# A Mamba and mixture-of-experts layer on one core: another PSUM bank for the transposed input, and a new order of all five instruction streams

### Which function is being tuned?

```python
x = x + _layernorm(_L0_attn_ref(_layernorm(x), ...))   # selective scan (Mamba)
x = x + _layernorm(_L0_ffn_ref(_layernorm(x), ...))    # mixture of experts

# selective scan: D_INNER = 256 channels, D_STATE = 16, D_CONV = 4, DT_RANK = 64
xi, z = jnp.split(x @ W_in, 2, axis=-1)
xc = silu(conv(xi, conv_w) + conv_b)                   # depthwise, causal, 4 taps
dt_r, Bp, Cp = jnp.split(xc @ W_x, [64, 80], axis=-1)
dt = softplus(dt_r @ W_dt + b_dt)
h = exp(dt * A) * h + dt * Bp * xc                     # for every token, channel and state
y = sum over the states of h * Cp
out = ((y + xc * D) * silu(z)) @ W_out

# experts: 8 of width 176, the two best of each token, and a shared one of width 352
logits = xf @ gate_w.T; scores = softmax(logits); top 2, weights normalised to 1
eo = (silu(xf @ wg[e]) * (xf @ wu[e])) @ wd[e]         # for every expert
y = sum over e of wdense[:, e] * eo + (silu(xf @ swg) * (xf @ swu)) @ swd
```

### What does the change do?

`home` decides the PSUM bank of each product. The transposed normalised input of a batch (`transpose_xn`, copied out by `take_xnT`) used misc and now uses the bank of the up products; what it computes is the same. For this bank map the streams of SyncE, GpSimd, ScalarE, VectorE and TensorE have all been given a new order, and the loop now covers i = 1 to 4 with items i to i + 3, where it covered i = 2 to 5 with items i - 2 to i + 2. The work is the same, and so are the helpers. Shown are the bank map, the starts of the openings, and the whole iterations of SyncE and ScalarE; "..." stands for what is left out.

```diff
@@ -154,7 +154,7 @@
         bank = {"misc": misc_bank[:], "g": g_ps[:], "u": u_ps[:], "f": f_ps[:].rearrange("p q m -> p (q m)"),
                 "y": y_ps[:].rearrange("p q m -> p (q m)"), "s0": s_ps[:, 0], "s1": s_ps[:, 1], "s2": s_ps[:, 2]}
         second_half = {"yT": "s1", "o": "s0", "x1T": "s2", "lg": "s1", "wf": "s1", "f": "y"}
-        whole = {"f": "f", "x1T": "g"}
+        whole = {"f": "f", "x1T": "g", "xnT": "u"}
 
         def home(stage, i, h=None):
 
@@ -319,32 +319,33 @@
             def opening():
-                load_x(1); store_bc(0); load_c(0, 0); load_b(0, 0); load_b(0, 1); load_c(0, 1); load_b(0, 2)
-                load_c(0, 2); load_b(0, 3); load_x(2); load_c(0, 3); store_bc(1); load_c(1, 0); load_b(1, 0)
...
+                load_xres(0); load_xres(1); load_x(1); store_bc(0); load_x(2); load_c(0, 0); load_b(0, 0)
+                load_c(0, 1); load_b(0, 1); load_c(0, 2); load_b(0, 2); load_b(0, 3); load_c(0, 3)
+                store_bc(1); load_b(1, 0); load_c(1, 0); load_b(1, 1); load_b(1, 2); load_c(1, 1)
...
             def iteration(i):
-                far, nxt, cur, older = i + 3, i + 1, i, i - 2
-                store_bc(nxt)
+                far, ahead, nxt, older = i + 3, i + 2, i + 1, i - 2
+                load_x(far)
+                load_b(ahead, 0)
+                load_b(ahead, 1)
+                load_c(ahead, 0)
                 store_y(older)
-                load_c(nxt, 0)
-                load_b(nxt, 0)
-                load_b(nxt, 1)
-                load_c(nxt, 1)
-                load_b(nxt, 2)
-                load_xres(cur)
-                load_c(nxt, 2)
-                load_b(nxt, 3)
-                load_x(far)
-                load_c(nxt, 3)
+                load_b(ahead, 2)
+                load_c(ahead, 1)
+                load_xres(nxt)
+                load_b(ahead, 3)
+                load_c(ahead, 2)
+                load_c(ahead, 3)
+                store_bc(far)
 
...
@@ -416,86 +417,88 @@
             def opening():
-                scales_x(0); scales_x(1); bu(0, 0); bu(0, 1); bu(0, 2); times_c(0, 1); bu(0, 3); bu(0, 4)
-                add_relu(0, 1); bu(0, 5); times_c(0, 5); bu(0, 6); make_u(0, 1); bu(0, 7); times_c(0, 7)
...
+                scales_x(0); scales_x(1); bu(0, 0); bu(0, 1); add_relu(0, 1); make_u(0, 1); bu(0, 2)
+                times_c(0, 1); bu(0, 3); bu(0, 4); bu(0, 5); times_c(0, 5); bu(0, 6); times_c(0, 7); bu(0, 7)
+                bu(0, 12); times_c(0, 21); bu(0, 13); add_relu(1, 0); bu(0, 14); times_c(0, 23); bu(0, 15)
+                times_c(0, 25); make_u(1, 0); times_c(0, 29); bu(1, 0); bu(1, 1); scales_x(2); bu(1, 2)
...
@@ -642,135 +645,135 @@
             def opening():
-                normalize_x(0); take_xnT(0); silu_conv(0, 0); silu_conv(0, 1); take_xproj(0); take_dt(0, 0)
-                softplus_log(0, 0); normalize_x(1); silu_z(0, 0); discount(0, 0); discount(0, 1)
-                discount(0, 2); silu_z(0, 1); discount(0, 3); take_dt(0, 1); discount(0, 4)
...
+                normalize_x(0); take_xnT(0); normalize_x(1); silu_conv(0, 0); silu_conv(0, 1); silu_z(0, 0)
+                take_xproj(0); silu_z(0, 1); take_dt(0, 0); softplus_log(0, 0); take_dt(0, 1)
+                softplus_log(0, 1); take_xnT(1); discount(0, 0); discount(0, 1); discount(0, 2)
+                discount(0, 3); discount(0, 4); silu_conv(1, 0); discount(0, 5); discount(0, 6)
+                discount(0, 7); discount(0, 8); discount(0, 9); discount(0, 10); discount(0, 11)
+                discount(0, 12); silu_conv(1, 1); discount(0, 13); discount(0, 14); take_xproj(1)
...
             def iteration(i):
-                ahead, nxt, cur, old, older = i + 2, i + 1, i, i - 1, i - 2
-                silu_tile(older, 5)
-                discount(old, 29)
-                discount(old, 30)
-                discount(old, 31)
-                silu_tile(older, 6)
-                silu_z(cur, 0)
-                discount(cur, 0)
-                discount(cur, 1)
-                discount(cur, 2)
-                silu_tile(older, 7)
-                silu_z(cur, 1)
-                discount(cur, 3)
-                take_dt(cur, 1)
-                discount(cur, 4)
-                softplus_log(cur, 1)
-                discount(cur, 5)
-                discount(cur, 6)
-                silu_tile(older, 8)
-                take_yT(old, 1)
-                discount(cur, 7)
-                discount(cur, 8)
-                silu_tile(older, 9)
-                silu_tile(older, 10)
-                normalize_o(old)
-                silu_tile(older, 11)
-                discount(cur, 9)
-                discount(cur, 10)
-                take_xnT(nxt)
-                discount(cur, 11)
-                discount(cur, 12)
-                silu_tile(older, 12)
-                normalize_x1(old)
-                silu_conv(nxt, 0)
-                discount(cur, 13)
-                discount(cur, 14)
-                discount(cur, 15)
-                discount(cur, 16)
-                silu_tile(older, 13)
-                silu_conv(nxt, 1)
-                discount(cur, 17)
-                take_x1T(old)
-                discount(cur, 18)
-                take_xproj(nxt)
-                discount(cur, 19)
-                silu_tile(old, 0)
-                discount(cur, 20)
-                router_exp(old)
-                discount(cur, 21)
-                silu_tile(old, 1)
-                normalize_f(older)
-                silu_tile(old, 2)
-                take_w_feat(old)
-                discount(cur, 22)
-                take_dt(nxt, 0)
-                discount(cur, 23)
-                softplus_log(nxt, 0)
-                discount(cur, 24)
-                discount(cur, 25)
-                silu_tile(old, 3)
-                normalize_x(ahead)
-                silu_tile(old, 4)
-                discount(cur, 26)
-                discount(cur, 27)
-                take_yT(cur, 0)
-                discount(cur, 28)
+                far, ahead, nxt, cur = i + 3, i + 2, i + 1, i
+                normalize_x(far)
+                silu_tile(cur, 10)
+                normalize_o(nxt)
+                take_xnT(far)
+                silu_tile(cur, 11)
+                discount(ahead, 9)
+                discount(ahead, 10)
+                discount(ahead, 11)
+                discount(ahead, 12)
+                silu_conv(far, 0)
+                silu_tile(cur, 12)
+                discount(ahead, 13)
+                normalize_x1(nxt)
+                discount(ahead, 14)
+                discount(ahead, 15)
+                discount(ahead, 16)
+                silu_conv(far, 1)
+                silu_tile(cur, 13)
+                discount(ahead, 17)
+                take_xproj(far)
+                take_x1T(nxt)
+                discount(ahead, 18)
+                discount(ahead, 19)
+                discount(ahead, 20)
+                router_exp(nxt)
+                silu_tile(nxt, 0)
+                silu_tile(nxt, 1)
+                take_w_feat(nxt)
+                silu_tile(nxt, 2)
+                discount(ahead, 21)
+                take_dt(far, 0)
+                discount(ahead, 22)
+                softplus_log(far, 0)
+                discount(ahead, 23)
+                discount(ahead, 24)
+                normalize_f(cur)
+                discount(ahead, 25)
+                take_yT(ahead, 0)
+                discount(ahead, 26)
+                silu_tile(nxt, 3)
+                discount(ahead, 27)
+                discount(ahead, 28)
+                silu_tile(nxt, 4)
+                silu_z(far, 0)
+                silu_tile(nxt, 5)
+                discount(ahead, 29)
+                discount(ahead, 30)
+                take_dt(far, 1)
+                discount(ahead, 31)
+                softplus_log(far, 1)
+                discount(far, 0)
+                discount(far, 1)
+                silu_tile(nxt, 6)
+                discount(far, 2)
+                discount(far, 3)
+                discount(far, 4)
+                silu_tile(nxt, 7)
+                silu_z(far, 1)
+                silu_tile(nxt, 8)
+                take_yT(ahead, 1)
+                discount(far, 5)
+                discount(far, 6)
+                discount(far, 7)
+                discount(far, 8)
+                silu_tile(nxt, 9)
 
...
@@ -957,154 +960,153 @@
             def opening():
-                stats_x(0); weave_taps(); round_weights(); rest_of_first_weights(); stats_x(1); make_dt(0, 0)
-                add_relu(0, 0); make_u(0, 0); rest_of_last_weights(); scan(0, 0); times_c(0, 0); scan(0, 1)
-                scan(0, 2); times_c(0, 2); scan(0, 3); times_c(0, 3); scan(0, 4); make_dt(0, 1); times_c(0, 4)
...
+                stats_x(0); weave_taps(); stats_x(1); round_weights(); rest_of_first_weights(); stats_x(2)
+                make_dt(0, 0); add_relu(0, 0); make_u(0, 0); rest_of_last_weights(); make_dt(0, 1); scan(0, 0)
```

(299 more changed lines are left out.)

550 lines of the change are left out of this document (137 added, 413 removed).

### What did one profiled run look like?

One profiled execution on the slowest core, in us unless ns is written; L12 is line 12 of the kernel. 1 busy time (PEld: TensorE's weight loads), 2 busy tenths in 40 slices (PEclk: granted clock), 3 DMA queues, 4 the chain that ended last, 5 costly groups with the idle time before them and its releaser, 6 DMA issues. The chain is left out here.

```text
span 679.6 us, 10814 instructions
## 1 busy us (share of the span) xinstructions
PE 593.2 (87%) x3570; PEld 470.0 (69%) x3570; DVE 606.3 (89%) x1113; ACT 564.8 (83%) x841; POOL 588.1 (87%) x416
## 2 busy tenths in 40 slices
PE   7478756899899989999899989998897988799896
PEld 5265644577767867777767866786675776588896
DVE  2989998889999999999899999999999999985643
ACT  2678685989999998999899999999998999682652
POOL 1199997699999999999999999999998999875444
PEclk8869897899999989999899989999998999999999
DMA  8552562074020922056011902283007510000000
GB/s 233 220 239 81 201 249 78 5 285 164 1 78 5 369 96 79 4 206 260 6 76 36 418 14 78 80 315 138 1 4 256 201 71 0 21 13 1 17 1 16
DMA packets 28439, 78.42 MB, mean 115 GB/s; under 512 B 4160, under 2 KB 19680, under 8 KB 20192
## 3 DMA queue, kind: packets, MB, share of 16 engines
q1 hardware_dynamic: 28384, 77.74, 30.4%
HBM read 75.11 MB, written 2.62 MB: 114 GB/s over the span
## 5 line engine op out<-in xcount | busy, mean ns | idle before, releaser
L402 POOL TENSOR_TENSOR hb<-u,b_all 128x1024 f32<-128x1024 f32 x128 | 303.9, 2381 | 15.2 <-PE y_ps L1190 11.1
L866 DVE TENSOR_TENSOR_SCAN s_ps<-s_ps,hb 128x512 f32<-128x512 f32 x176 | 212.7, 1216 | 3.7 <-POOL hb L402 2.3
L510 ACT ACT_TABLE_LOAD x149 | 191.2, 1283 | 3.4 <-PEq L1468 0.7
L584 ACT ACTIVATE s_ps<-dt,a_neg 128x512 f32<-128x512 f32 x256 | 169.5, 686 | 17.5 <-DVE hb L873 13.2
L1190 PE MATMUL y_ps<-ident,hb 128*128 128x128 f32 x1024 | 146.4, 280 | 14.0 <-POOL hb L409 7.5
L1190 PEld LDWEIGHTS y_ps<-ident,hb 128*128 128x128 f32 x1024 | 122.3, 144 | 35.3 <-DVE hb L873 11.0
L416 POOL TENSOR_TENSOR act<-act,w_feat 128x512 f32<-128x512 f32 (+1 forms) x99 | 115.1, 1165 | 23.6 <-DVE act L944 17.5
L873 DVE TENSOR_TENSOR hb<-s_ps,c_all 128x512 f32<-128x512 f32 x176 | 119.3, 683 | 2.9
L637 ACT ACTIVATE silu_g<-g_ps 128x512 f32<-128x512 f32 (+3 forms) x126 | 69.2, 549 | 44.6 <-PE g_ps L1235 38.7
L409 POOL TENSOR_TENSOR hb<-hb,c_all 128x512 f32<-128x512 f32 x80 | 102.3, 1281 | 0.9 <-DVE hb L866 0.9
L944 DVE TENSOR_TENSOR act<-silu_g,u_ps 128x512 f32<-128x512 f32 (+3 forms) x126 | 78.0, 619 | 24.4 <-PE u_ps L1235 14.2
(11 more groups left out here) (172 smaller groups left out, 916.1 us busy)
## 6 DMA issues: line engine op xcount, KB each, us to landing
c_all<-bc_dram SPq DMA_DIRECT2D x32, 1024.0 KB, 5.1
b_all<-bc_dram SPq DMA_DIRECT2D x32, 1024.0 KB, 8.2
xln<-in_L_attn_x_dram SPq DMA_DIRECT2D x8, 256.0 KB, 2.9
x<-in_L_attn_x_dram SPq DMA_DIRECT2D x8, 256.0 KB, 6.0
out_dram<-y_out SPq DMA_DIRECT2D x7, 256.0 KB, 2.7
c_all<-in_L_ffn_wg_dram SPq DMA_DIRECT2D x1, 704.0 KB, 6.5
c_all<-in_L_ffn_wu_dram SPq DMA_DIRECT2D x1, 704.0 KB, 6.4
w_down<-in_L_ffn_wd_dram SPq DMA_DIRECT2D x1, 704.0 KB, 6.1
```

Source lines behind the costliest of these rows:

```text
L402: G.tensor_tensor(hb[:, n % SLOTS:n % SLOTS + 2], u[:, h].unsqueeze(1).broadcast_to([P, 2, L]), b_all[:, s:s + 2], ALU.mult).then_inc(bu_r ...
L510: A.preload_act_table_set(name)
L584: A.activation(s_ps[:, n % BANKS], dt[:, h], ACT.Exp, scale=a_neg[:, h, s:s + 1]).then_inc(dA_ready, 1)
L866: V.tensor_tensor_scan(h_of, s_ps[:, n % BANKS], hb[:, n % SLOTS], 0.0, ALU.mult, ALU.add).then_inc(scan_done, 1)
```

### How fast was the old version?

| what | value |
|---|---|
| time, median of 3 runs | 679.96 us (679.83 to 680.80) |
| the profiled execution's own time | 681.39 us |
| span of the profile | 679.6 us |
| PE busy | 593.2 us (87%) |
| DVE busy | 606.3 us (89%) |
| ACT busy | 564.8 us (83%), of it 191.2 us in 149 table loads |
| POOL busy | 588.1 us (87%) |
| DMA | 78.42 MB, mean 115 GB/s |
| granted TensorE clock, mean | 0.953 |

### What did the forecast say?

The prediction took GpSimd, with VectorE just behind, to bound the middle of the run. Table loads -5 us, early stalls -4 us and opening +5 us gave -4 us from 679.96; it predicted 676.5 us, range 666 to 689 us.

### Did it help?

Slower: a run takes 2.6% more time than it did.

| | before | after |
|---|---|---|
| time, median | 680.38 us (679.83 to 682.62) | 698.16 us (695.33 to 701.95) |
| ratio | 1 | 1.0255, 95% interval 1.0219 to 1.0290 |
| span of the profile | 679.6 us | 693.5 us |
| DVE busy | 606.3 us | 621.7 us |
| ACT busy | 564.8 us | 537.0 us |

A forecast was written before the change was run, and what follows sets the result against it.

The forecast's parts named there:

- the sum: Whole kernel: -5 us from table loads, -4 us from early stalls, +5 us from the opening, together -4 us from 679.96.
- the first: Middle of the run: no operation is removed, so GpSimd's work stays and only its idle time, about 2 us in 70, can be won.
- The late opening: Opening: first SiLU waits behind normalising batch 1, GpSimd's first product starts about 7 us later, 2 to 3 us return: +5 us.
- The gain: Batches and early stretch: less table switching on ScalarE gives -5 us and fewer early stalls give -4 us.
- Removing four table loads per batch: ScalarE: sixteen loads per iteration instead of twenty, about 5 us per batch, of which 1 us reaches the bound: -5 us.
- early stalls: GpSimd's idle time of 11 us between 100 and 170 us, of which the new order was to win 4 us.
- Pricing the bank at nothing: PSUM: moving the transposed input from the misc bank to the up bank was priced at nothing.
- The rival that was named, 686 us,: Opening costs its full 8 us, early stalls stay, middle wins only 2 us: 686 us; chance of slower overall 0.39.

### Why was the prediction wrong?

The prediction said -4 us, 676.5 us with a range from 666 to 689 (its sum gives 676.0); measured were 698.16 us against 680.38, 17.8 us more.

**The main cause was not in the sum at all.** The step that failed is the first: as no operation is added or removed, the prediction took the busy time of GpSimd and VectorE as given and let a new order change only their idle time. VectorE's busy time grew by 15.4 us. In the new order one VectorE instruction of the router, a product of 128x4 numbers from SBUF to SBUF, comes while GpSimd has instructions back to back, and is held until GpSimd lets it in: 5.7 us each in three of the eight batches and 22.3 us over all nine executions, against 3.4 us before. With its input, the sum over the experts, in PSUM and nothing else changed, every execution took 0.15 us and the kernel 678.02 us instead of 698.16. The same edit in the old kernel took off only 3.2 us, and with their sums in PSUM both orders take the same time (678.02 and 678.06 us): moving the sum brings 17.0 us more in the new order than in the old, of the 17.8 us measured. This fits what the Trainium skill says in SBUF — State Buffer, section Who interferes with whom: VectorE and GpSimd share a port pair that one of them holds for a whole instruction while the other is blocked, and `tensor_scalar` is among the operations that can take it, when its operands meet the conditions for that. With a PSUM input the product was never held here. The traces agree in that the five executions of over 1 us all ended within 0.1 us of the end of a GpSimd instruction. They add that the wait can go on over several: at 288.52 us it lasted through three of GpSimd's (2.37, 1.26 and 2.33 us), until GpSimd itself had to wait for VectorE, and GpSimd then stood idle for 5.0 us.

**The cost is as large as the hold because VectorE was at the bound.** It was busy for 69 us in 70; the scans and statistics that the other engines needed next all stood behind it. Batches 3 to 5 took 78.8 us with the hold and 73.3 us without: 5.5 us, for a product that took 5.6 us longer. With only the opening of batch 0 put back, three batches with holds of 5.4 to 5.7 us took 78.4 to 78.9 us, and the one between them with a hold of 2.1 us took 75.1.

**The late opening was forecast and its size about right.** The prediction said that the first SiLU would wait for batch 1 to be normalised, the projection's copy would be 4 to 5 us late, GpSimd's first product 7 us, and the net cost 5 us. Measured: 6.3 us, 9.4 us, and 6.7 us net when the opening alone was put back (691.43 us), 5.7 us with the sum in PSUM as well. With the old order of the opening the first scan starts at 33.5 us instead of 45.8. The path was in part another than said: VectorE had the first time step ready at 40.5 us, GpSimd waited for the load of B until 41.5, and the first scan then stood behind the time step of the second half.

**The gain was forecast and came, hidden.** Removing four table loads per batch, which come with switches between SiLU and exponential, was to give 1 us per batch, and fewer early stalls 4 us, 9 us in all. The table loads went from 149 to 125 (30.8 us of ScalarE), from 20 to 16 in each batch of the loop. With the hold removed, batches 3 to 5 took 73.3 us instead of 75.3, and from the end of batch 0 to the end of the kernel 573.8 us instead of 586.6: 12.8 us gained, and 10.1 against the old order with its sum in PSUM too (583.9 us). That this is close to 9 us is luck. The early stalls gave nothing by this measure: batches 1 and 2 took 148.3 us against 147.9. Batches 3 to 5 gave about 2 us each instead of 1, and the rest came at the end, where what follows the start of the last scan took 62.1 us instead of 68.4. And 5.9 of the 10.1 us only make up for batch 0, which ends that much later even with the old opening (97.7 us against 91.9, both with the sum in PSUM). That it is the table loads and not the rest of the new order that gives it was not tried.

**Pricing the bank at nothing fits this order only.** In the old order the kernel with the transposed input in the up bank, and the one product of VectorE moved that this needs, took 700.56 us, 19 us more, as the transpose waits 3.6 us for the bank in each batch of the loop. In the new order the wait that the trace shows there is 0.4 us. The map judged alone would have been read wrongly; the new order with the old map was not tried.

**The rival that was named, 686 us,** had the opening at its full cost and little gain. It pointed the right way but held only a part of the reason; no rival asked whether an engine could slow another down while both have work.

**What adds up:** moving the sum to PSUM took 20.1 us off the new order, putting the opening back 6.7 us, and with both the kernel took 672.33 us against 680.67 for the kernel before, so -8.3 us remain for the rest of the new order. Together 18.5 us, where 17.8 were measured. The last term is what is left over, not something that a run measured alone, and about 3 us of it the old order gets too when its sum is in PSUM.

**Open:** why the product got in at the first boundary between two GpSimd instructions in some batches (2.10 us at 525.01 us) and only at the third in others (5.7 us), in the same stream. The spread of the time of the kernel after, 695.33 to 701.95 us, would fit more or fewer long holds, but only one of its executions has a profile: in that one, from the end of batch 0 on, 591.0 us became 573.8 without the hold, 17.2 us for 21.0 us less of the product, where the medians of the two kernels differ by 20.1. That a shared port is what holds the product is the Trainium skill's account; here was shown only that the operand's place decides.

### What carries over to other kernels?

When a reordering moves the time and the work is the same, compare the mean time of every small instruction before looking at waits: here the hold showed as busy time, and VectorE looked full while its neighbours went idle. The `tensor_scalar` of VectorE that works from SBUF to SBUF on a few numbers waited for GpSimd up to 36 times its own length (5.75 us against 0.16); on a path where both are at the bound, put its operand in PSUM, which here cost nothing. A new order has a phase between engines that its author didn't choose, so such an instruction may be harmless in one order and cost 3% in the next, as here.

### What did the runs show of the hardware?

- A `tensor_scalar` of 128x4 f32 from SBUF to SBUF took 0.16 us alone and up to 5.75 us beside GpSimd; with a PSUM input it took 0.15 us in all 27 executions, nine in each of three kernels.
- The hold can outlast a GpSimd instruction: 5.73 us through three in a row (2.37, 1.26, 2.33 us), until GpSimd waited for VectorE, though in other batches of the same kernel it ended with the first (0.52 us at 220.03 us, 2.10 us at 525.01 us).
- GpSimd itself didn't get slower: its product for two units took 2381 ns on average before and 2389 ns after.
